# Other orders at eight places of a six-block perceiver kernel: last softmax division, first feed-forward tile, folds and queries of the latent attention

**Profiler page.** One profiled execution on the slowest core, in us unless ns is written; L12 is line 12 of the kernel. 1 busy time (PEld: TensorE's weight loads), 2 busy tenths in 40 slices (PEclk: granted clock), 3 DMA queues, 4 the chain that ended last, 5 costly groups with the idle time before them and its releaser, 6 DMA issues.

```text
span 573.8 us, 7762 instructions
## 1 busy us (share of the span) xinstructions
PE 538.2 (94%) x2910; PEld 430.9 (75%) x2910; DVE 363.5 (63%) x739; ACT 272.9 (48%) x508; POOL 150.3 (26%) x173
## 2 busy tenths in 40 slices
PE   5999999999899999999999989989797999999997
PEld 2665766867688877799799778779685777777775
DVE  4588489969879985565465479789557343454400
ACT  5875313358956245553553554443145454564200
POOL 5240200400846032121111135100020332596000
PEclk9999999999999999999999999999999999999999
DMA  8430223160070302401220020301004331110000
GB/s 346 193 147 1 107 114 146 51 243 1 0 284 2 116 41 73 175 1 58 100 93 1 1 93 0 140 2 50 1 1 192 124 138 69 50 51 1 2 37 37
DMA packets 7380, 47.08 MB, mean 82 GB/s; under 512 B 816, under 2 KB 1072, under 8 KB 4272
## 3 DMA queue, kind: packets, MB, share of 16 engines
q1 hardware_dynamic: 7344, 46.59, 21.4%
HBM read 45.54 MB, written 1.05 MB: 81 GB/s over the span
## 4 chain that ended last, share of the span: by engine, by line
PE 61%; DVE 25%; ACT 7%; issue 4%; DMA 1%; SPq 1%; POOL 0%; DVEq 0%; ACTq 0%
PE bank L469 12%; PE bank L471 11%; PE bank L470 11%; PE bank L558 3%; DVE STG L1882 2%; PE bank L683 2%; PE bank L808 2%; PE bank L1012 2%; PE bank L1013 2%; PE bank L1011 2%; PE bank L771 2%; DVE CONST L1568 2%; PE bank L732 2%; PE bank L480 1%; DMA STG<-in_wq 1%
## 5 line engine op out<-in xcount | busy, mean ns | idle before, releaser
L2002 POOL TENSOR_SCALAR PW<-PW,CONST 128x256 f32<-128x256 f32 x64 | 30.0, 482 | 119.5 <-DVE CONST L1785 109.5
L1941 POOL TENSOR_TENSOR RING<-STG,RING 128x512 fp32r<-128x512 f32 (+1 forms) x27 | 31.7, 1202 | 104.0 <-ACT RING L1342 62.1
L469 PE MATMUL bank<-XT,RING 128*128 128x512 f32 (+1 forms) x104 | 38.3, 369 | 5.0 <-DVE XT L1409 2.7
L1409 DVE TENSOR_TENSOR PTW<-bank,PTW 128x512 fp32r<-128x512 f32 x32 | 22.1, 690 | 32.8 <-ACT PTW L1080 32.8
L1882 DVE TENSOR_TENSOR STG<-STG,bank 128x512 f32<-128x512 f32 x33 | 22.5, 683 | 31.8 <-ACT STG L1376 31.7
L1308 ACT ACTIVATE PW<-bank,CONST 128x256 f32<-128x256 f32 x32 | 15.2, 475 | 51.5 <-DVE CONST L1772 51.4
L1970 POOL TENSOR_SCALAR STG<-STG,CONST 128x512 f32<-128x512 f32 x24 | 19.6, 840 | 73.5 <-DVE CONST L1576 73.5
L470 PE MATMUL bank<-XT,RING 128*128 128x512 f32 (+1 forms) x104 | 37.1, 357 | 0.0
L471 PE MATMUL bank<-XT,RING 128*128 128x512 f32 (+1 forms) x104 | 37.1, 357 | 0.0
L683 PE MATMUL bank<-FCT,XT 128*128 128x512 f32 x128 | 31.5, 397 | 0.7 <-ACT HB L1214 0.5
L711 PE MATMUL bank<-PJT,HT 128*128 128x512 f32 x128 | 30.4, 393 | 0.3 <-issue 0.3
(11 more groups left out here) (309 smaller groups left out, 1590.5 us busy)
## 6 DMA issues: line engine op xcount, KB each, us to landing
STG<-in_queries SPq DMA_DIRECT2D x4, 2176.0 KB, 8.6
STG<-in_mlp SPq DMA_DIRECT2D x11, 704.0 KB, 4.1
STG<-in_values SPq DMA_DIRECT2D x4, 1280.0 KB, 6.1
STG<-in_fc SPq DMA_DIRECT2D x4, 1024.0 KB, 5.8
STG<-in_pj SPq DMA_DIRECT2D x4, 1024.0 KB, 4.8
STG<-in_fold_qk SPq DMA_DIRECT2D x1, 2048.0 KB, 11.9
STG<-in_fold_vo SPq DMA_DIRECT2D x1, 2048.0 KB, 7.5
WDF<-in_wd SPq DMA_DIRECT2D x2, 1024.0 KB, 6.8
```

What stands on the lines that cost most here:

```text
L469: pe.matmul(o, w[0], m[0], start=start, stop=False, skip_group_check=shared)
L1409: dve.tensor_tensor(dst, psum(x)[:, :] if src is None else src, high.bitcast(F32), ALU.subtract).then_inc(*freed(x))
L1941: last = pool.tensor_tensor(dst[:, s], raw[:, s], high[:, s].bitcast(F32), ALU.subtract)
L2002: last = pool.tensor_scalar(pw[:, b % 4, i, :], pw[:, b % 4, i, :], mxs[:, u + 4 + i:u + 5 + i], 1.0, ALU.mult, ALU.mult)
```

**Starting point.**

- time, median of 3: 576.42 us (576.42 to 576.87)
- the profiled execution: its own time / span of its instructions: 575.97 us / 573.8 us
- TensorE matmul busy: 538.2 us (94% of the span)
- VectorE busy: 363.5 us (63%)
- ScalarE busy: 272.9 us (48%)
- GpSimd busy: 150.3 us (26%)
- granted TensorE clock, mean: 0.999 of full speed

**Reference program.**

```python
# block 1: attention over a context, 16 heads of 32 (causal softmax), then Wout
x = x + xattn0(layernorm(x), ctx)
# block 2: single-head causal attention, qkv and o_proj folded (Wqk, Wvo); then
# block 3: feed-forward with row-wise clipping and ternary weights
def bitlinear(x, w):
    xn = layer_norm(x)
    g = max(abs(xn), axis=-1)
    x_hat = clip(xn * 128 / g, -128 + eps, 128 - eps) * g / 128
    w_hat = sign(round(w / (mean(abs(w)) + eps))) * mean(abs(w))
    return x_hat @ w_hat.T
x = x + bitlinear(gelu(bitlinear(layernorm(x), w_fc)), w_proj)
# block 4: latent attention, 16 heads, 256 context rows, low-rank queries
q_big = einsum('bshk,hkq->bshq', (x @ Wq.T).reshape(b, s, H, K), w_kc_q)
q_r   = einsum('bshq,hqr->bhsr', q_big, W_qr)
k_r   = einsum('bld,hdr->bhlr', kv_rope, W_kr)
attn  = softmax(einsum('bhsr,bhlr->bhsl', q_r, k_r))
ctx_c = einsum('bhsl,bld->bhsd', attn, kv_rope)
out   = einsum('bhsd,hkd->bshk', ctx_c, w_kc_kv).reshape(b, s, H * K) @ Wo.T
...   # block 5: state-space mixer; block 6: gated feed-forward with low-rank experts
```

**Patch.** Only orders change; every product and every eviction is still made once, with the same operands.

- Block 1: the last softmax division (group 3) goes ahead of the low part of the fold `Wqk 1`; TensorE does one quarter of the fold `Wqk 3` ahead of the last transposes of probabilities; two bank turns are exchanged.
- Feed-forward: the statistics and means of the first hidden tile go ahead of the low part of `T2 2` and of the scales of tiles 2 and 3, which go behind the clipping of that tile's rows; TensorE transposes `T2 3` ahead of the small product `wp`.
- Latent attention, group 0: `wo2 2` and `wo2 3` go directly behind the scores of steps 2 and 3.
- Groups 1 and 2: `w3` one step earlier, the first `qr` one step earlier, all four `qp` in step 5 (two were in step 6), and `wo2 2` in step 6 (it was in step 5).
- Group 3: the low parts of `wo2 2` and `wo2 3` stand in their own step rather than behind the next maxima; the addition of `y3 1` and its statistics move to the end of their step, behind the low part of `cc`.

```diff
 def psum_plan():
-    ... O(1) + [("Wqk", 1)] + PT(2) + [("Wqk", 2)] + O(2) ...
+    ... O(1) + [("PT", 2, 0), ("Wqk", 1), ("PT", 2, 1), ("Wqk", 2)] + O(2) ...
-    order += [("T2", 1)] + fc(0) + [("T2", 2)] + fc(1) + [("wp",), ("T2", 3)]
+    order += [("T2", 1)] + fc(0) + [("T2", 2)] + fc(1) + [("T2", 3), ("wp",)]
 def attention_step(n):
     if g == 0:
-        order += {1: [("w3", 1, 1)], 2: [("wo2", 0, 2)], 3: [("wo2", 0, 3)],
+        if s in (2, 3):
+            order.insert(1, ("wo2", 0, s))
+        order += {1: [("w3", 1, 1)],
                   4: [("qr", 1, 0), ("qr", 1, 1)], 5: [("qp", 1, 0), ("qp", 1, 1)], 6: [...]}.get(s, [])
     elif g + 1 < G1:
-        order += {2: [("w3", g + 1, 0)], 3: [("w3", g + 1, 1)], 4: [("qr", g + 1, 0), ("qr", g + 1, 1)],
-                  5: [("qp", g + 1, 0), ("qp", g + 1, 1)], 6: [("qp", g + 1, 2), ("qp", g + 1, 3)]}.get(s, [])
+        order += {1: [("w3", g + 1, 0)], 2: [("w3", g + 1, 1)], 3: [("qr", g + 1, 0)], 4: [("qr", g + 1, 1)],
+                  5: [("qp", g + 1, h) for h in range(HG)]}.get(s, [])
     if 0 < g < G1 - 1:
-        order += {4: [("wo2", g, 0), ("wo2", g, 1)], 5: [("wo2", g, 2)], 6: [("wo2", g, 3)]}.get(s, [])
+        order += {4: [("wo2", g, 0), ("wo2", g, 1)], 6: [("wo2", g, 2), ("wo2", g, 3)]}.get(s, [])
 # TensorE
+            fold_qk(3, 0, 1)
             probs0_transposed(3)
-            fold_qk(3, 0, 2)
+            fold_qk(3, 1, 3)
             values0(3)
             ...
-            fold_qk(3, 2, KC)
+            fold_qk(3, 3, KC)
             ...
             up0(1)
+            tokens0(3)
             pe.wait_ge(pj_summed, 4)
             ...
-            tokens0(3)
             up0(2)
 # VectorE
             softmax0_shift(3)
+            softmax0_divide(3)
             fold_low("Wqk", 1)
-            softmax0_divide(3)
             ...
             tokens0(3)
-            low_tile("T2", 2, xt_high, 2 * T + 3)
-            up_scaled(2, 4)
             hidden_stats(0)
             hidden_means(0)
+            low_tile("T2", 2, xt_high, 2 * T + 3)
             hidden_clipped(0)
+            up_scaled(2, 4)
             low_tile("T2", 3, xt_high, 2 * T + 4)
             ...
+            own = [(G1 - 1, 2), (G1 - 1, 3)]
             for n in range(STEPS):
                     if x[0] == "sc":
                         ...
-                                if y[0] == "wo2":
+                                if y[0] == "wo2" and y[1:] not in own:
                                     fold_low1(y)
                     elif x[0] == "ptr":
                         ...
-                        if n == NB * G1:
-                            add_to_x(("y3", G1 - 1, 1), 1)
-                            x_stats(1)
                     ...
-                    elif x[0] != "wo2":
+                    elif x[0] != "wo2" or x[1:] in own:
                         fold_low1(x)
+                if n == NB * G1:
+                    add_to_x(("y3", G1 - 1, 1), 1)
+                    x_stats(1)
```

More of the change, by code:

```diff
@@ L61, in psum_plan @@
     order += [("q", 0), ("q", 1)] + S(0) + [("K", 2), ("q", 2)] + S(1) + [("K", 3), ("q", 3)] + PT(0) + S(2) + O(0)
-    order += [("Wqk", 0)] + PT(1) + S(3) + O(1) + [("Wqk", 1)] + PT(2) + [("Wqk", 2)] + O(2) + PT(3) + [("Wqk", 3)] + O(3)
+    order += [("Wqk", 0)] + PT(1) + S(3) + O(1) + [("PT", 2, 0), ("Wqk", 1), ("PT", 2, 1), ("Wqk", 2)] + O(2) + PT(3) + [("Wqk", 3)] + O(3)
     order += [("TO", t) for t in range(T)] + [("y0", t) for t in range(T)] + [("Wvo", 0), ("Wvo", 1)]
```

**Predicted.** TensorE was taken to bound nearly the whole kernel, with gains only where it waits. The terms 1.7 - 0.2 - 0.2 - 1.4 + 1.1 gave 1.0 us gained, called 1.2: 575.2 us, range 573.2 to 577.0.

**Outcome.** Slower: a run takes 1.1% more time than it did.

The changed kernel takes 583.14 us against 576.64 us for the kernel before, measured side by side: a ratio of 1.0109 (95% interval 1.0093 to 1.0125), slower by about 6.3 us. The forecast was 575.2 us, in a range of 573.2 to 577.0.

A forecast was written before the change was run, and what follows sets the result against it.

The forecast's parts named there:

- Feed-forward: Feed-forward: the 1.8 us wait for the clipped tile goes, but a wait reappears ahead of the down product; 0.2 us lost.
- Group 0: Latent attention, group 0: two 0.7 us waits for GpSimd end on the same loop; idle time moves, 0 gained.
- Block 1: Block 1, last transposes: division one eviction earlier and a quarter fold remove the 1.8 us wait; 1.7 us gained.
- Groups 1 and 2: Latent attention: more evictions ahead of the maxima and output product; 0.2 us lost in group 1, about 1.4 in group 2.
- Group 3: Latent attention, group 3: `wo2` evictions no longer wait for maxima, output product gets `cc` earlier; 1.1 us gained.
- slower: Whole kernel, over 0.2% slower, chance 0.15; strongest way: groups 1, 2 pay all 1.8 us, group 3 gains nothing, about 578.5.

**Why the prediction was wrong.**

The kernel was forecast to gain 1.2 us, and lost about 6.3. The main cause of the loss is one reordering in the feed-forward. It puts a chain of small VectorE operations (the scales of tiles 2 and 3) behind the mean that lets GpSimd start rounding a million weights. Beside GpSimd most links of that chain take 0.63 us instead of 0.16, and the chain 7.2 us instead of 2.7. A token tile's low part stands behind the chain; TensorE waits 6.2 us for it, and then runs at half clock (granted 0.50 from 152 to 158 us), so that the next eight matmuls take 3.76 us instead of 2.09. The feed-forward part alone, on the kernel before, gave 582.13 us against 576.52 us; taken out of the changed kernel it left 577.09 us. With only the scales moved ahead of the mean, the chain took 2.7 us again and the kernel 578.19 us; with the order kept and GpSimd made to wait for the scales, the chain took 2.7 us too.

**Feed-forward: the scales and the low part "only move behind the clipping", and a short wait ahead of the down product costs 0.2 us. This step failed.** It assumed that the scales cost the same at their new place. That the tile would be ready earlier was right (its first transposes began 2.5 us earlier, on top of the 2.3 us gained ahead of this stretch). But the durations were read where GpSimd was idle, and the mean just ahead of the new place starts 11.7 us of GpSimd work, which the trace of before already had. Measured: 5.6 us lost. With the scales moved ahead of that mean, a wait did come up ahead of the down product as forecast, 2.0 us, and the stretch gained 0.3 us. So the size was then nearly right, but not the reason: what held that product up was ScalarE, which had waited 1.72 us for GpSimd's rounded weights, and not the place of VectorE's operations. The forecast also overlooked that the exchanged bank turns tie the last transposes to that token tile; with them put back the wait moved to the next product and was still 5.8 us.

The Trainium skill has the rule behind it: "SBUF — State Buffer", section "Who interferes with whom", says that a VectorE instruction with two SBUF inputs, or in a mode that uses both ports, contends with GpSimd's reads, and that the later of the two is blocked until the other has finished. By that rule each link waits for the piece of GpSimd's work that is under way, and the trace agrees: GpSimd's pieces there follow each other every 0.67 us, the ten slow links each end within 0.03 us of the end of a piece, and the first link after the last piece is fast.

**Group 0: the two waits for GpSimd end on the same loop, "the idle time moves, 0 gained". Half right.** The idle time did move, from two waits of 0.7 us into one of 2.0. What was missed is that ScalarE works by the same step order: it now copies the fold's high part ahead of that of the transposes, which delays VectorE's reciprocals and GpSimd behind them. In the changed kernel GpSimd's multiplications start 3.40 us apart in these steps (231.45, 234.85, 238.25), where they started 2.92 us apart before. In the two profiled executions with this wait and full clock behind it (with the scales moved, and with GpSimd made to wait), that costs 0.4 and 0.5 us. In the changed kernel the half clock behind the wait makes it 2.1.

**Block 1: 1.7 us gained by the earlier division. Right:** the wait of 1.8 us is gone and 1.9 us are gained.

**Groups 1 and 2: 0.2 and 1.4 us lost by more evictions ahead of the output product. Nearly right:** 2.0 us are lost up to the first output product of group 2, about 0.7 in group 1 and 1.3 in group 2. That product now waits 1.8 us for the folds' low parts.

**Group 3: 1.1 us gained. Right:** 1.3 us are gained up to the mixer.

**The clock was in no term.** Every term above counts only waits. The changed kernel ran at a mean clock of 0.985 and the profiled execution of the kernel before at 0.999. The 0.9 us lost in blocks that the change does not touch are most likely not its work: all seven other profiled executions, whichever parts of the change they held, took 0.7 to 1.3 us longer there than the one of the kernel before, and 15 of 19 other executions of the kernel before itself had a lower mean clock than that one, 0.994 to 0.997.

**The sum.** Apart from the feed-forward the terms add up to 1.2 us gained. With the feed-forward part put back, the kernel was 0.14% longer than before (0.01 to 0.27), about 0.8 us. The trace of that run has 2.1 us lost in group 0 and 0.7 us in the untouched blocks, more than all the rest gained. With the folds of group 0 put back as well it was 0.10% shorter (0.23 shorter to 0.04 longer), which neither shows nor excludes the 1.2 us. The forecast gave "slower" a chance of 0.15 and expected it from groups 1 and 2, up to about 578.5 us; it came from the feed-forward.

**What to carry to other kernels.**

Before a chain of small VectorE operations is moved, look at what GpSimd does at its new place: a duration read beside an idle GpSimd does not hold beside a busy one, and here it quadrupled. Check also what an operation just ahead releases on another engine, and in which order every engine that follows a shared list will now run. Idle time of TensorE gathered into one long wait may cost more than the same time in short ones: behind the single wait of 2.0 us in group 0 the clock was at half in three of five profiled executions, behind two of 0.7 us in none of three. That this made the kernel longer is not shown: with the feed-forward put back in both, the mean clock of ten executions was 0.993 with the single wait and 0.993 with the two.

Read the clock of the execution that a forecast starts from. The profiled execution of the kernel before had full clock behind every wait after the first 50 us, and no other profiled execution here did.

**What the runs showed of the hardware.**

VectorE and GpSimd held each other up, one instruction at a time. Beside GpSimd's pieces of 128x512 numbers, 0.69 us each, most VectorE operations on 128x2 numbers took 0.63 us instead of 0.16; two on 128x1 numbers, at 143.3 us, kept their 0.15 and 0.14 us. It went the other way too: one piece that began during the clipping, a VectorE operation on 128x2048 numbers, took 1.65 us in the changed kernel and 1.66 us in the kernel before; in the run that made GpSimd begin only after the clipping, no piece took over 0.70 us. So the trace of before already had a sign of what the scales would meet.

After the first 50 us and up to the last matmul the half clock followed a wait of TensorE each time, but the wait's length alone does not decide. Two waits of the mixer, 2.7 and 2.6 us, stand in all eight profiled executions and are touched by no part of the change. The clock fell to half behind both in seven executions, and behind neither in that of the kernel before. The longer one (before, then after; the stretch holds the wait and what follows it):

```profile
core 0: us, PE busy (x), PEclk, DMA share, GB/s
...
404.00:414.00 10.00, 7.31 (x61) 1.00 0.00 0
```

```profile
core 0: us, PE busy (x), PEclk, DMA share, GB/s
...
150.00:160.00 10.00, 6.81 (x22) 0.66 0.00 0
410.00:420.00 10.00, 7.31 (x49) 0.83 0.00 0
```

In both stretches TensorE is busy for all but the 2.7 us of the wait, but gets through 49 matmuls in the second and 61 in the first. In the profiled executions a wait of 5.7 us or more after the first 50 us was followed by half clock every time (four of four); the 2.0 us wait of group 0 in three of the five that had it, and the 1.8 us wait of group 2 in one of the six that had it. The Trainium skill, "TensorE: Matmul & The Clock Gate", section "What's actually happening", says that the clock follows how busy TensorE has lately been, as seen by a monitor that runs free of the kernel. That the same wait is followed by half clock in one execution and by full clock in another agrees with that; no run here was made to show it.

The time of a kernel goes with its mean clock. Of nineteen executions of the kernel before, eight took 575.05 to 575.46 us at 0.997 or more, and eleven 576.43 to 577.29 us, ten of these at 0.996 or less. With the scales moved, ten executions spread from 574.76 to 578.92 us: the five longest, from 578.64 us, were granted 0.988 to 0.990, the others 0.993 to 0.996. Whether the clock makes the whole of that spread was not tried.
